# Row gathers issued two slots ahead of the store, and the copy out moved into the experts' block

### Which function is being tuned?

```python
def _L0_gnn_ref(x, adj, w):
    A = adj + jnp.eye(adj.shape[0], dtype=adj.dtype)
    d_inv_sqrt = jax.lax.rsqrt(jnp.sum(A, axis=1))
    A_hat = A * d_inv_sqrt[:, None] * d_inv_sqrt[None, :]
    return jax.nn.elu((A_hat @ x) @ w)

def _L0_ffn_ref(x, gate_w, gate_b, w1, b1, w2, b2):
    B, S, H, E, K = (8, 2048, 256, 8, 2)
    logits = jnp.einsum('bsh,he->bse', x, gate_w) + gate_b
    topk_vals, topk_idx = jax.lax.top_k(logits, K)
    topk_weights = jax.nn.softmax(topk_vals, axis=-1)
    mask = jax.nn.one_hot(topk_idx, E, dtype=topk_weights.dtype)
    weights = jnp.einsum('bske,bsk->bse', mask, topk_weights)
    h = jax.nn.relu(jnp.einsum('bsh,ehf->bsef', x, w1) + b1)
    expert_out = jnp.einsum('bsef,efh->bseh', h, w2) + b2
    return jnp.einsum('bseh,bse->bsh', expert_out, weights)
x = x + _L0_gnn_ref(_layernorm(x, axis=-1), adj, L0_gnn_w)
x = x + _L0_ffn_ref(_layernorm(x, axis=-1)[None], L0_ffn_gate_w, ...)[0]
```

### What does the change do?

A gather is issued behind the store of the slot six before it rather than four; the first six gathers come ahead of the first store rather than the first four. There are four `xg` buffers as before, and a gather waits for its buffer as before. The block `deliver` is gone: its two DMAs are issued within the experts' block, by the sync engine and ScalarE, each after it has waited for all stores itself.

```diff
--- before.py
+++ after.py
@@ -1332,7 +1332,7 @@
             self.of(1)
 
 
-def experts(nc, ctx, b1a, b2a, rows, sums, consts, at, ids, dst, gates, tile_expert, due, weights):
+def experts(nc, ctx, b1a, b2a, rows, sums, consts, at, ids, dst, gates, tile_expert, due, weights, out):
     def sb(name, shape, dt=F32):
         return ctx.enter_context(nc.sbuf_tensor(name, shape, dt))
 
@@ -1344,6 +1344,8 @@
 
     UNROLL = 16
     RG = 4
+
+    AHEAD = 2
     xg = sb("xg", [P, RG, C])
     xgr = sb("xgr", [P, C], F32R)
     xgl = sb("xgl", [P, C], F32R)
@@ -1362,6 +1364,7 @@
 
     xg_loaded = [sem(f"xg_loaded{i}") for i in range(RG)]
     added = [sem(f"added{i}") for i in range(2)]
+    out_stored = sem("out_stored")
     xg_turned = sem("xg_turned")
     xg_high = sem("xg_high")
     xg_low = sem("xg_low")
@@ -1396,6 +1399,16 @@
         for q in range(first, SLOTS + 1):
             stage(q, q % 4, known.around(q, q))
 
+    def all_added(eng):
+        eng.wait_ge(added[0], 16 * ((SLOTS + 1) // 2))
+        eng.wait_ge(added[1], 16 * (SLOTS // 2))
+
+    @block.sync
+    def _(sp):
+        all_added(sp)
+        sp.dma_start(out[0:N // 2, :], sums[0:N // 2, :]).then_inc(out_stored, 16)
+        sp.wait_ge(out_stored, 16 * 2)
+
     @block.gpsimd
     def _(pool):
         def gather(q):
@@ -1418,14 +1431,13 @@
             pool.indirect_dma_start(sums, bass.IndirectOffsetOnAxis(ap=dst[:, q:q + 1].bitcast(U32), axis=0),
                                     yo[:, q % 2, :], None, compute_op=ALU.add).then_inc(added[q % 2], 16)
 
-        for q in range(RG):
+        for q in range(RG + AHEAD):
             gather(q)
         for q in range(SLOTS):
             add(q)
-            if q + RG < SLOTS:
-                gather(q + RG)
-        pool.wait_ge(added[0], 16 * ((SLOTS + 1) // 2))
-        pool.wait_ge(added[1], 16 * (SLOTS // 2))
+            if q + RG + AHEAD < SLOTS:
+                gather(q + RG + AHEAD)
+        all_added(pool)
 
     @block.scalar
     def _(act):
@@ -1449,6 +1461,8 @@
                                ).then_inc(yo_ready, 1)
 
         stages(act, stage)
+        all_added(act)
+        act.dma_start(out[N // 2:N, :], sums[N // 2:N, :]).then_inc(out_stored, 16)
 
     @block.vector
     def _(dve):
@@ -1536,25 +1550,6 @@
         stages(pe, stage)
 
 
-def deliver(nc, ctx, sums, out):
-
-    PARTS = 2
-    out_stored = ctx.enter_context(nc.semaphore("out_stored"))
-    block = ctx.enter_context(nc.Block())
-
-    def part(ap, k):
-        return ap[k * N // PARTS:(k + 1) * N // PARTS, :]
-
-    @block.sync
-    def _(sp):
-        sp.dma_start(part(out, 0), part(sums, 0)).then_inc(out_stored, 16)
-        sp.wait_ge(out_stored, 16 * PARTS)
-
-    @block.scalar
-    def _(act):
-        act.dma_start(part(out, 1), part(sums, 1)).then_inc(out_stored, 16)
-
-
 def graph_then_experts(nc, x, adj, adj_rows, w, gate_w, gate_b, w1, b1, w2, b2, const, out):
     at, width = const_slices()
     rows = nc.dram_tensor("rows", [N, C], F32, kind="Internal").ap()
@@ -1591,9 +1586,7 @@
             graph_layer(nc, ctx, x, adj, adj_rows, w, gate_w, gate_b, b1, b2, const, rows, notes, sums, consts, at, acc,
                         ids, dst, gates, tile_expert, due, raw, weights, spare, b1a, b2a)
         with ExitStack() as ctx:
-            experts(nc, ctx, b1a, b2a, rows, sums, consts, at, ids, dst, gates, tile_expert, due, weights)
-        with ExitStack() as ctx:
-            deliver(nc, ctx, sums, out)
+            experts(nc, ctx, b1a, b2a, rows, sums, consts, at, ids, dst, gates, tile_expert, due, weights, out)
 
 
 # ---- launch: one core; inputs and outputs as the reference has them ----
```

### What did one profiled run look like?

How to read it: one execution, slowest core, us unless ns; L and a number is a source line. 1 busy time by engine, 2 the same in 40 slices (tenths; PEclk the granted TensorE clock), 3 DMA queues, 4 the chain that set the end, 5 groups by cost and what they waited for, 6 DMA issues and landing times. The chain is left out here.

```text
span 883.0 us, 16213 instructions
## 1 busy us (share of the span) xinstructions
PE 725.7 (82%) x5436; PEld 677.5 (77%) x5437; DVE 520.6 (59%) x1045; ACT 391.4 (44%) x549; POOL 313.8 (36%) x418
## 2 busy tenths in 40 slices
PE   5879789999999999999996205888888888888860
PEld 4879789999999999999996204777677677767650
DVE  3665775777767657686767742555555555555430
ACT  4666665546446455666455330333233333333220
POOL 3000000000000012236877731666666666666640
PEclk9789999999999999999999556999999999999995
DMA  9968878766767763778996892343333333334325
GB/s 338 408 278 345 319 305 314 289 219 248 284 220 273 257 243 140 273 251 238 159 197 146 149 255 89 53 66 57 63 63 59 59 60 59 60 60 65 60 37 195
DMA packets 55992, 160.12 MB, mean 181 GB/s; under 512 B 7361, under 2 KB 37185, under 8 KB 43329
## 3 DMA queue, kind: packets, MB, share of 16 engines
q1 hardware_dynamic: 38896, 136.89, 46.5%
q0 software_dynamic: 15904, 19.35, 13.8%
q10 hardware_dynamic: 1136, 3.15, 1.4%
HBM read 141.20 MB, written 22.35 MB: 185 GB/s over the span
## 5 line engine op out<-in xcount | busy, mean ns | idle before, releaser
L1187 PE MATMUL ps_prod<-w1r,w2r 128*128 128x256 f32 x1664 | 308.7, 286 | 11.5 <-DVE w2r L919 7.8
L1187 PEld LDWEIGHTS ps_prod<-w1r,w2r 128*128 128x128 f32 x1664 | 264.0, 194 | 12.2 <-DVE w2r L919 8.3
L1187 PE MATMUL ps_prod<-w1l,w2r 128*128 128x256 f32 x832 | 237.0, 285 | 0.0
L919 DVE TENSOR_TENSOR w2r<-raw,w2r 128x2048 fp32r<-128x2048 f32 x55 | 126.1, 2292 | 82.7 <-ACT w2r L742 82.5
L1187 PEld LDWEIGHTS ps_prod<-w1l,w2r 128*128 128x128 f32 x832 | 161.3, 194 | 0.0
L742 ACT ACTIVATE w2r<-raw 128x2048 fp32r<-128x2048 f32 x55 | 105.1, 1911 | 126.5 <-PE ps_prod L1187 100.4
L1418 POOL DMA_INDIRECT sums<-yo,dst x71 | 112.7, 1588 | 94.2 <-ACT yo L1448 92.0
L696 POOL MEMSET eb<- 128x256 f32 x1 | 0.3, 311 | 296.7 <-DVE w1l L944 296.7
L1443 ACT ACTIVATE hr<-ps_ht 128x512 fp32r<-128x512 f32 x71 | 42.5, 598 | 112.9 <-PE ps_ht L1533 112.9
L1525 PE MATMUL ps_o<-w2r,hr 128*128 x284 | 85.8, 302 | 3.9 <-issue 2.4
L672 POOL DMA_INDIRECT notes<-note,place x64 | 79.6, 1243 | 25.2 <-issue 18.9
(11 more groups left out here) (183 smaller groups left out, 1366.8 us busy)
## 6 DMA issues: line engine op xcount, KB each, us to landing
raw<-adj_in SPq DMA_DIRECT2D x55, 1024.0 KB, 6.9
raw<-adj_rows_in SPq DMA_DIRECT2D x18, 1024.0 KB, 8.2
spare_l<-adj_rows_in SPq DMA_DIRECT2D x9, 1024.0 KB, 7.9
spare_r<-adj_rows_in SPq DMA_DIRECT2D x8, 1024.0 KB, 8.1
spare_r<-adj_in SPq DMA_DIRECT2D x5, 1024.0 KB, 6.0
ring_end<-w_in SPq DMA_DIRECT2D x10, 512.0 KB, 17.8
acc<-x_in SPq DMA_DIRECT2D x8, 512.0 KB, 12.4
spare_l<-adj_in SPq DMA_DIRECT2D x4, 1024.0 KB, 7.1
```

Source lines behind the costliest of these rows:

```text
L919: dve.tensor_tensor(al[:, b.n % 2, :, :], ring(b.slot), ar[:, b.n % 2, :, :].bitcast(F32), ALU.subtract).then_inc(a_low, 1)
L1187: last = pe.matmul(halves[b.group.half][:, i, :], lhs, rhs, start=(b.first and sub == 0 and i % 2 == 0 and q == 0), stop=(b.closes and sub ...
```

### How long did it take before?

| | |
|---|---|
| time, median of 3 (lowest to highest) | 880.82 us (879.66 to 884.19) |
| profiled execution: own time, span | 884.87 us, 883.0 us |
| TensorE clock granted, mean | 0.935 |
| busy: PE, PEld | 725.7 us (82%), 677.5 us (77%) |
| busy: DVE, ACT, POOL | 520.6 us (59%), 391.4 us (44%), 313.8 us (36%) |

### Faster or slower?

The kernel now needs 5.7% less time.

The changed kernel takes 832.15 us (median of 4 runs, 831.01 to 833.76) where the kernel before, with the run beside it, takes 882.51 us (median of 4). The ratio is 0.9433, with a 95% interval of 0.9397 to 0.9469: 50.4 us less. The forecast was 837 us, with a range of 827 to 850.

What follows compares the result with a forecast made beforehand. TensorE, held up by late gathers in the experts' block, was taken as the bound: 880.8 - 40 (slots) - 4 (end) = 837 us, range 827 to 850 us.

Steps and rivals of the forecast that it cites:

- The gather came late because of where it was issued: Experts' block, 71 slots: TensorE waits for the next tile's gather, issued behind its slot's store; two slots sooner lands 8 us earlier.
- The buffer is free in time, and GpSimd has room: Experts' block: the overwritten tile is already transposed when the store is issued; GpSimd's issues of 1.55 and 0.99 us still fit.
- The other way that the prediction named: Stores and gathers in flight lengthen each other's landing until GpSimd sets a slot over 4.3 us: about 883 us.
- What the waits are worth: TensorE's 44.8 us idle before transpositions, less about 3 for the first gather and 2 for stores awaiting stores: 40 us gained.
- The slot that the prediction read: One slot in the experts' block, to shrink from 4.11 us by the matmul's 0.42 us wait towards 3.69 us.
- The end: After the last store: waiting on stores directly gives back about 4 of the 4.6 us between its landing and the copy out.

### Why was the prediction right, and where its sum was short?

**The cause.** What made the kernel 50.4 us faster (ratio 0.9433, interval 0.9397 to 0.9469) is that TensorE no longer waits for the gather of its next tile, as it did 47 times in the 70 slots behind the first, since that gather is no longer issued behind a store whose own wait for a result made it late. With only the gathers sooner the kernel took 837.76 us against 882.52, which is 44.8 us of it; with only the copy moved it took 877.24 us, which is 5.3 us. The two sum to 50.1 us. The forecast gained 44 us: 40 in the slots and 4 at the end.

**The gather came late because of where it was issued: right.** The prediction said that the gather came behind the store of its slot, which waits for that slot's result. The rows of the kernel before close this into a loop over two slots:

```profile
804.01 0.50 ACT L1448 ACTIVATE yo<-plain,gate 128x256 f32<-128x256 f32 x1
...
804.79 1.59 POOL L1418 DMA_INDIRECT sums<-yo,dst  x1 [1.04 <-ACT yo L1448]
...
806.69 0.99 POOL L1404 DMA_INDIRECT xg<-rows,ids  x1 [0.31 <-issue]
```

The gather for slot q + 4, issued at 798.33 us behind the store of slot q, lands and lets TensorE transpose at 801.15 (2.82 us). In that stage TensorE makes `ps_o` of slot q + 2, whose `yo` starts at 804.01 (2.86 us), its store at 804.79 (0.78 us) and, behind the store, the gather for slot q + 6 at 806.69 (1.90 us). That is 8.36 us for two slots, 4.18 us each, while TensorE itself needs 3.60 us (the median distance of two transpositions after the change). Over the whole block, two slots took 8.45 us in the median before and take 7.20 us after. With the gather one slot sooner, the same 8.36 us would have three slots to go by, 2.8 us each, and the loop is under TensorE's 3.60. These measurements speak for this loop:

- With the gathers one slot sooner instead of two the kernel took 831.57 us, the same as the full change (832.15 us).
- 0.18 us more between store and gather (a memset by GpSimd) made the kernel before take 889.1 us against 883.19, 5.9 us more (2.6 to 7.9), which agrees with half of it in each of 70 slots (6.3) and not with all of it (12.6); two slots took 8.58 us in the median instead of 8.45. In the changed kernel the same work cost nothing (831.71 us).
- With the gathers replaced by direct loads of 128 consecutive rows, which are not the slot's rows but as many bytes, and which the sync engine issues as soon as a buffer is free, the slots of the kernel before went from 4.35 to 3.68 us, against 3.69 with the sooner gathers alone; the whole took 833.66 us.

**The buffer is free in time, and GpSimd has room: right.** The prediction said that the buffer that the sooner gather overwrites is transposed already when the store is issued. In the changed kernel GpSimd's gathers waited for a transposition once, 2.1 us, at the first use of a buffer again, and in the steady slots GpSimd stood idle only about 0.31 us before each, which is put down to issue. GpSimd still waits about 0.5 us a slot for `yo`. The other way that the prediction named, that stores and gathers in flight lengthen each other's landing until GpSimd sets the slot, did not occur: the medians are 3.8 us for a store and 2.8 us for a gather, before and after.

**What the waits are worth: the term that was mis-sized.** The prediction took TensorE's idle time before the transpositions, 44.8 us, less 3 us for the first gather and 2 us for stores: 40 us. The slots gave 45.7 us, between that and the 63.7 us of the weight loads (68.9 less 5.2). The slot that the prediction read, 4.11 us shrinking by 0.42 to 3.69, was shorter than the mean of the block, which went from 4.35 to 3.70 us. Three things were off:

- The idle time of a matmul is counted from the shown end of the one before, and that end lies later than the next matmul needs it. Before, the last weight load of `ps_h` starts at 800.12 us and the transposition at 801.15, 1.03 us later; after, it is 743.14 and 743.60, 0.46 us. So this slot lost 0.57 us where the row says 0.42:

```profile
800.12 0.19 PEld L1502 LDWEIGHTS ps_h<-w1r,xgl 128*128 128x128 f32 x1
...
743.14 0.19 PEld L1516 LDWEIGHTS ps_h<-w1r,xgl 128*128 128x128 f32 x1
```

Taken the same way, each of the 47 waits behind the first gather's lost 0.15 to 0.17 us more than its row says, 7.5 us in all. The Trainium skill ("Perfetto Trace Analysis", section "Summary: the profiler window per engine type") says of TensorE that the end in its reported window is an estimated one. The trace fits that: after, the transposition starts at 743.60 us, while the matmul before it is shown as busy until 743.76.
- The first gather costs 4.9 us before and after, and not 3: I had taken only its landing. This goes the other way, by 2 us.
- Nothing was lost to stores that wait for a store. GpSimd's waits for the store before are 8.7 us over 8 times before and 8.8 over 8 after (both from 560 us on). They were on the loop before, through the gather behind them; now that the rows come early, their 2 us of the sum had no ground. How much of the gain is theirs was not measured by itself.

With these three the sum is 44.8 - 4.9 + 7.5 = 47.4 us, 1.7 us over the 45.7. Of this, 0.9 us is the second slot, which took 3.14 us before and 4.04 us after, though TensorE did not wait for a gather there in either: the granted clock was 0.50 until 546 us before and until 547 us after, from first transpositions at 541.6 and 539.5 us. The other 0.8 us stay open. By the loop, the median of two slots gives 35 x (8.45 - 7.20) = 43.8 us; how much the slots with a late store or late code give beyond it was not taken apart.

**The end: right, the term a little small.** The prediction gave 4 of the 4.6 us between the last store's landing and the copy's issue. The gap went from 8.38 to 3.76 us, which is all of the 4.6, and with only the copy moved the whole kernel gained 5.3 us (3.1 to 7.3 by the interval).

**Not in the sum: the clock in the tail.** Before, TensorE waited 2.24 us for the last gather, until 845.94 us, and from 847 us on ran at half clock. The wait, and stretches of the kernel before (busy us of each engine, then the granted clock, DMA share, GB/s):

```profile
845.94 0.44 PE L1513 MATMUL ps_xt<-consts,xg 128*128 128x128 f32 x2 [2.24 <-DMA xg<-rows,ids]
...
844.00:847.00 3.00, 1.06 (x9) 1.06 (x10) 0.77 (x3) 0.38 (x1) 1.26 (x2) 1.00 0.68 78
847.00:850.50 3.50, 3.50 (x15) 3.21 (x15) 1.37 (x3) 0.99 (x2) 0.07 (x1) 0.51 0.00 0
850.50:857.00 6.50, 4.25 (x31) 3.70 (x30) 2.29 (x5) 1.15 (x3) 3.12 (x3) 1.00 0.28 26
```

and of the changed kernel, around its last transposition at 798.2 us:

```profile
794.00:798.00 4.00, 4.00 (x28) 3.52 (x27) 2.57 (x6) 1.78 (x5) 1.62 (x2) 1.00 0.37 49
798.00:808.00 10.00, 7.73 (x54) 6.56 (x52) 4.82 (x11) 2.45 (x6) 4.79 (x5) 1.00 0.29 30
```

In these stretches the clock granted is 1.2 GHz (0.51) for 3.5 us before and 2.4 GHz (1.00) throughout after. With the gathers as before and only the copy moved, TensorE waited 1.89 us for the last gather, and the granted clock was 1.00 from 845 to 856 us behind it; in the kernel before with the memset added it fell again, to 0.57 from 850 to 854 us. From the last transposition to the last store it is 12.6 us in both executions with the drop, 11.5 us with only the copy moved, and 11.4 us in the changed kernel. So the 1.2 us of this stretch go with the clock, and not with the late gather by itself. The drop came right behind a wait, but not in every execution with late gathers, and no run took its cause apart.

### What carries over to other kernels?

A wait that is short in each pass can be a closed loop: follow the late transfer back from its issue to the instruction that the issuing engine stood behind, and on until you meet the transfer again, then divide the loop's length by the passes that it spans (8.36 us over two slots here) and compare it with what the busiest engine needs (3.60 us). An issue queue in program order ties a prefetch to whatever stands before it; one pass more of distance was enough here, and costs no buffer as long as the old one is already free at that place. To size the gain, take the distance between starts of the same instruction in passes with and without the wait rather than the sum of the idle times, since TensorE's idle times here read too small on the matmuls (44.8 us, the first gather's 4.9 us included) and too large on the weight loads (68.9 us) for the 45.7 us that the slots gave.

### What was not expected of the hardware?

- A memset of 128x128 by GpSimd, shown as 0.78 us, moved the gather behind it by only 0.18 us: it starts at 800.55 us, 1.03 us after the store's start, while the store's span is shown as 1.59 us, and overlaps it. So these spans cannot be added up as costs; the starts are what can be subtracted.
- A direct load of 128 KB issued by the sync engine landed in 2.0 us, against 2.8 us for the gather of as many bytes issued by GpSimd (medians).
